# Down products of the 308-slot units with W2 stationary and turned back afterwards

### What is the reference?

```python
gates = softmax(xf @ Wg.T)                # xf: the layer-normed rows
topw, topi = top_k(gates, 2)
buf = zeros((E, C + 1, D)).at[e_ord, pos].add(xf[tok_ord])[:, :C]
h = gelu(einsum('ecd,edh->ech', buf, W1) + b1[:, None, :])
y = einsum('ech,ehd->ecd', h, W2) + b2[:, None, :]
out = einsum('tk,tkd->td', cw, y_tk)      # y of each token's two slots, weighted by its gates
x = x + out
```

### What does the change do?

In the third unit of each expert but the last (seven units), W2 becomes the stationary side and the 308 gelu columns the moving one: 48 products instead of 72, whose output has the 256 values on the partitions, in two banks. ScalarE takes them out of PSUM and adds b2, now also held as a column for each expert (one small load, two transposes and a copy at the start). TensorE turns them back with six transposes, in the next unit's up product before its third chunk; VectorE applies the gates half way through that unit's hidden values. The first pass of the loop over units is written out. GpSimd's code is the same.

```diff
@@ sync @@
-                    sp.wait_ge(y_summed, UT * UE * e + 1)
+                    sp.wait_ge(y_ready, UT * UE * e + 1)
@@ which units @@
+        def turned_down(u, last):
+            return u % UE == UE - 1 and not (last and u == BODY - 1)
+        def turned_before(it, u):
+            return u % UE == 0 and not (isinstance(it, int) and it == 0 and u == 0)
+        def turned_place(j):
+            return (ps_y[2][:, 0:D], ps_y[2][:, D:2 * D], ps_y[0][:, 0:D])[j]
@@ scalar, at the end of a step @@
+                if turned_down(u, last):
+                    here, N = 2 * it + u // UE, unit_cols(u)
+                    act.wait_ge(y_turned, upto(UT * here))
+                    for d in range(KD):
+                        act.wait_ge(down_made, UT * unit + (2, UT + 1)[d])
+                        act.sem_inc(act_waits, 1)
+                        act.activation(yT_sb[:, d, 0:N], ps_y[d][:, 0:N], ACT.Identity, bias=cols(b2T[:].rearrange("p e k -> p (e k)"), KD * here + d, 1)).then_inc(yT_made, 1)
@@ vector @@
+                def turned_outputs():
+                    e, p = 2 * it + u // UE - 1, (u - 1) % BODY
+                    dve.wait_ge(y_added, landed(UT * (unit - 2)))
+                    for j in range(UT):
+                        m = tile_rows(p, j)
+                        dve.wait_ge(y_turned, UT * e + j + 1)
+                        dve.sem_inc(dve_waits, 1)
+                        dve.tensor_scalar(y_out[0:m, p % 2, j], turned_place(j)[0:m], gate_of[0:m, p % 3, j:j + 1], None, ALU.mult).then_inc(y_ready, 1)
+
                 if not last or u + 1 < BODY:
-                    hidden_parts(it, u + 1)
+                    hidden_parts(it, u + 1, halfway=turned_outputs if turned_before(it, u) else None)
                 if not last or u + 2 < BODY:
                     input_low(it, u + 2)
+                if turned_down(u, last):
+                    return
@@ tensor @@
+            def turn_back(it, u):
+                e = 2 * it + (u // UE if u >= 0 else -1)
+                for d in range(KD):
+                    pe.wait_ge(yT_made, KD * e + d + 1)
+                for j in range(UT):
+                    m = tile_rows(u, j)
+                    for d in range(KD):
+                        ins = pe.transpose(turned_place(j)[0:m, d * P:(d + 1) * P], yT_sb[:, d, j * P:j * P + m], ident[:])
+                    ins.then_inc(y_turned, 1)
@@ tensor, in up @@
+                    if meanwhile and c == 2:
+                        meanwhile()
@@ tensor, in down @@
-                pe.wait_ge(y_summed, UT * unit + 1)
+                pe.wait_ge(y_ready, UT * unit + 1)
+                if turned_down(u, last):
+                    N = unit_cols(u)
+                    for d in range(KD):
+                        to, cut = ps_y[d][:, 0:N], slice(d * P, (d + 1) * P)
+                        for c in range(HC):
+                            if d == 0:
+                                pe.wait_ge(h_lo_made, HC * unit + c + 1)
+                            hi, lo = (h[u % 2][:, c, 0:N] for h in (h_hi, h_lo))
+                            pe.matmul(to, w2_hi[par][:, c, cut], hi, start=(c == 0), stop=False)
+                            pe.matmul(to, w2_lo[par][:, c, cut], hi, start=False, stop=False)
+                            ins = pe.matmul(to, w2_hi[par][:, c, cut], lo, start=False, stop=(c == HC - 1))
+                        ins.then_inc(down_made, (1, UT - 1)[d])
+                    return
@@ tensor, step3 @@
-                    up(it, u + 1)
+                    up(it, u + 1, meanwhile=(lambda: turn_back(it, u - 1)) if turned_before(it, u) else None)
```

More of the change, by code:

```diff
@@ L69, in xattn_moe, with tile_rows, unit_cols @@
     assert KD == 2 and PB == 4 and ST % UT == 0 and UE == 3 and KEYS == 64 and P < CD <= 2 * P and TILES % 2 == 0
+    def tile_rows(u, j):
+        return LAST if u % UE == UE - 1 and j == UT - 1 else P
+    def unit_cols(u):
+        return (UT - 1) * P + tile_rows(u, UT - 1)
     with ExitStack() as stack:
@@ L100, in xattn_moe @@
         b2_wide = sb("b2_wide", [P, 2, D])
+        b2_sb = sb("b2_sb", [E, D])
+        b2T = sb("b2T", [P, E, KD])
         gathered = sb("gathered", [P, 3, UT, ROW])
@@ L207, in xattn_moe @@
         y_sum = sb("y_sum", [P, UT, D])
+        yT_sb = sb("yT_sb", [P, KD, unit_cols(UE - 1)])
         y_out = sb("y_out", [P, 2, UT, D])
         ctx_in, wk_in, wq_in, wv_in = sem("ctx_in"), sem("wk_in"), sem("wq_in"), sem("wv_in")
-        bq_in, b1_in, wg_in = sem("bq_in"), sem("b1_in"), sem("wg_in")
+        bq_in, b1_in, wg_in, b2T_in = sem("bq_in"), sem("b1_in"), sem("wg_in"), sem("b2T_in")
         consts = sem("consts")
@@ L257, in xattn_moe @@
         down_made, y_summed, y_ready, y_added = sem("down_made"), sem("y_summed"), sem("y_ready"), sem("y_added")
+        yT_made, y_turned = sem("yT_made"), sem("y_turned")
         x_pairs = x.rearrange("b s d -> (b s) d").rearrange("(n t p) d -> n p t d", t=2, p=P)
@@ L294, in steps_of_part3 @@
         def steps_of_part3(eng, step):
-            with eng.Fori(0, UNITS // BODY - 1) as it:
+            for u in range(BODY):
+                step(0, u, False)
+            with eng.Fori(1, UNITS // BODY - 1) as it:
                 for u in range(BODY):
@@ L311, in count_cols @@
             return ps[:, at:at + CHOICES * CH] if late else ps[:, 0:at]
[L313 to L317, removed]
         def landed(tiles):
@@ L344, in _ @@
             load_x(0, 0)
+            sp.dma_start(b2_sb[:], b2).then_inc(b2T_in, 16)
             sp.dma_start(wv_sb[:, 0, 0:D], Wv[0:P, :]).then_inc(wv_in, 16)
@@ L700, in _ @@
             g_ps = bank[0][:, E * HC:E * HC + KD * E]
+            b2_ps = bank[0][:, E * HC + KD * E:E * HC + 2 * KD * E]
+            dve.tensor_copy(b2T[:].rearrange("p e k -> p k e"), b2_ps.rearrange("p (k e) -> p k e", k=KD))
             dve.tensor_copy(wgT[:], g_ps.rearrange("p (k e) -> p k e", k=KD)).then_inc(small_copied, 1)
@@ L997, in step3 @@
                     m, tile = tile_rows(u, j), UT * unit + j
+                    added = 2 * UT * (2 * it + u // UE) + UT * (u % UE) + j
                     dve.wait_ge(down_made, tile + 2)
                     dve.tensor_tensor(y_sum[0:m, j], ps_y[j][0:m, 0:D], b2_wide[0:m, par], ALU.add).then_inc(y_summed, 1)
-                    dve.wait_ge(y_summed, tile + 2)
+                    dve.wait_ge(y_summed, added + 2)
                     dve.tensor_scalar(y_out[0:m, u % 2, j], y_sum[0:m, j], gate_of[0:m, u % 3, j:j + 1], None, ALU.mult).then_inc(y_ready, 1)
@@ L1035, in _ @@
             for k in range(KD):
-                ins = pe.transpose(bank[0][:, E * HC + k * E:E * HC + (k + 1) * E], wg_mid[:, k * P:(k + 1) * P], ident[0:E, 0:E])
+                pe.transpose(bank[0][:, E * HC + k * E:E * HC + (k + 1) * E], wg_mid[:, k * P:(k + 1) * P], ident[0:E, 0:E])
+            pe.wait_ge(b2T_in, 16)
+            for k in range(KD):
+                ins = pe.transpose(bank[0][:, E * HC + (KD + k) * E:E * HC + (KD + k + 1) * E], b2_sb[:, k * P:(k + 1) * P], ident[0:E, 0:E])
             ins.then_inc(prep_pe, 1)
@@ L1174, in turn, with up @@
                 ins.then_inc(turned, 1)
-            def up(it, u, halfway=None):
+            def turn_back(it, u):
[7 more added lines that the diff above has]
+                    ins.then_inc(y_turned, 1)
+            def up(it, u, halfway=None, meanwhile=None):
                 unit, N, e, par = BODY * it + u, unit_cols(u), 2 * it + u // UE, (u // UE) % 2
@@ L1196, in up, with down @@
                     ins.then_inc(up_made, 1)
-            def down(it, u):
+            def down(it, u, last):
                 unit, e, par = BODY * it + u, 2 * it + u // UE, (u // UE) % 2
-                pe.wait_ge(y_summed, UT * unit + 1)
+                pe.wait_ge(y_ready, UT * unit + 1)
[12 more added lines that the diff above has]
+                    return
                 if u % UE == 0:
@@ L1220, in step3 @@
                 if not last or u + 1 < BODY:
-                    up(it, u + 1)
+                    up(it, u + 1, meanwhile=(lambda: turn_back(it, u - 1)) if turned_before(it, u) else None)
                 if not last or u + 2 < BODY:
                     turn(it, u + 2)
-                down(it, u)
+                down(it, u, last)
             steps_of_part3(pe, step3)
```

### What does the profiler show before the change?

The page is one execution under the profiler, slowest core; times in us unless marked ns, Lnnn a source line. Parts: engine busy times, 40 slices in busy tenths (PEclk is TensorE's granted clock), DMA queues, the critical chain, the costliest instruction groups (busy, mean ns, idle before and its releaser), DMA issues. The chain is left out here.

```text
span 593.0 us, 10955 instructions
## 1 busy us (share of the span) xinstructions
PE 516.6 (87%) x3437; PEld 478.1 (81%) x3437; DVE 421.2 (71%) x999; ACT 202.6 (34%) x452; POOL 326.0 (55%) x360
## 2 busy tenths in 40 slices
PE   4986774653999999999999999999999999999980
PEld 2765661323999999999989999999999999999980
DVE  6588789872766877667868768776778777887520
ACT  1145555311633343323433333433234332323200
POOL 8146655006346567565676665586656766543232
PEclk9998785555999999999999999999999999999995
DMA  6335553106212453324243333534242434221221
GB/s 180 128 108 180 158 182 126 38 0 227 56 26 37 115 130 45 112 37 119 40 117 86 76 58 88 128 45 110 37 118 40 125 61 96 32 24 18 28 28 21
DMA packets 40157, 50.11 MB, mean 85 GB/s; under 512 B 4528, under 2 KB 35864, under 8 KB 40128
## 3 DMA queue, kind: packets, MB, share of 16 engines
q0 software_dynamic: 13312, 18.05, 18.1%
q1 hardware_dynamic: 22592, 27.38, 14.2%
q10 hardware_dynamic: 4224, 4.33, 2.2%
HBM read 32.14 MB, written 17.60 MB: 84 GB/s over the span
## 5 line engine op out<-in xcount | busy, mean ns | idle before, releaser
L519 POOL DMA_INDIRECT out_dram<-y_out,unit_token x72 | 115.5, 1605 | 166.9 <-DVE y_out L1001 119.6
L633 ACT ACTIVATE h_f<-bank,b1T 128x384 f32<-128x384 f32 (+1 forms) x192 | 107.3, 561 | 261.8 <-PE bank L1195 195.8
L979 DVE CAST h_hi<-h_f 128x384 fp32r<-128x384 f32 (+1 forms) x192 | 132.6, 697 | 44.3 <-ACT h_f L633 42.1
L1211 PE MATMUL bank<-w_hi,h_hi 128*128 128x256 f32 (+1 forms) x576 | 163.5, 284 | 0.5 <-DVE y_sum L999 0.5
L1212 PE MATMUL bank<-w_lo,h_hi 128*128 128x256 f32 (+1 forms) x576 | 161.4, 280 | 0.0
L1213 PE MATMUL bank<-w_hi,h_lo 128*128 128x256 f32 (+1 forms) x576 | 161.2, 280 | 0.0
L1191 PE MATMUL bank<-in_hi,w_hi 128*128 128x384 f32 (+1 forms) x384 | 129.8, 338 | 9.8 <-POOL w_lo L471 6.0
L1192 PE MATMUL bank<-in_hi,w_lo 128*128 128x384 f32 (+1 forms) x384 | 127.1, 331 | 0.0
L1195 PE MATMUL bank<-in_lo,w_hi 128*128 128x384 f32 (+1 forms) x384 | 126.8, 330 | 0.0
L972 DVE TENSOR_TENSOR h_lo<-h_f,h_hi 128x384 fp32r<-128x384 f32 (+1 forms) x192 | 106.2, 563 | 0.0
L1211 PEld LDWEIGHTS bank<-w_hi,h_hi 128*128 128x128 f32 (+1 forms) x576 | 104.3, 181 | 1.2 <-DVE y_sum L999 0.7
(11 more groups left out here) (169 smaller groups left out, 519.8 us busy)
## 6 DMA issues: line engine op xcount, KB each, us to landing
w_raw<-in_L_ffn_W_dram SPq DMA_DIRECT2D x16, 1024.0 KB, 5.4
rows_scratch<-rows ACTq DMA_DIRECT2D x8, 528.0 KB, 3.0
x_sb<-in_x_dram SPq DMA_DIRECT2D x16, 256.0 KB, 2.9
out_dram<-x SPq DMA_DIRECT2D x16, 256.0 KB, 2.9
gathered<-rows_scratch,unit_token POOLq DMA_INDIRECT x72, 2.9
out_dram<-y_out,unit_token POOLq DMA_INDIRECT x72
b_wide<-in_L_ffn_b_dram SPq DMA_DIRECT2D x8, 128.0 KB, 5.3
wq_sb<-in_L_xattn_Wq_dram SPq DMA_DIRECT2D x1, 256.0 KB, 3.1
```

What stands on the lines that cost most here:

```text
L519: pool.indirect_dma_start(out[:, :], bass.IndirectOffsetOnAxis(ap=unit_token[0:n_rows, u, j:j + 1], axis=0), y_out[0:n_rows, u % 2, j, :], ...
L633: act.activation(h_f32[:, chunk % 3, 0:N], ps_up[chunk % 3][:, 0:N], ACT.Gelu, bias=cols(b1T, HC * e + c, 1)).then_inc(gelu_made, 1)
L979: dve.tensor_copy(h_hi[u % 2][:, c, 0:N], h_f32[:, chunk % 3, 0:N]).then_inc(h_hi_made, 1)
L1211: pe.matmul(to, hi, w2_hi[par][:, c, :], start=(c == 0), stop=False)
```

### What were the times without the change?

| | |
|---|---|
| Time, median of 3 runs (lowest to highest) | 595.05 us (594.19 to 596.32) |
| Profiled execution | 594.76 us, span 593.0 us |
| TensorE products busy | 516.6 us (87%), 3437 |
| Weight loads busy | 478.1 us (81%) |
| VectorE busy | 421.2 us (71%) |
| GpSimd busy | 326.0 us (55%) |
| ScalarE busy | 202.6 us (34%) |
| Down products, lines 1211 to 1213 | 163.5 + 161.4 + 161.2 us, 1728 |
| TensorE idle for GpSimd's low halves of W1 | 6.0 us in 6 waits |

### Did it help?

The edit cost 9.3% of the run time.

The changed kernel takes 650.80 us (median of 4 runs, 648.96 to 651.49); the kernel before took 595.52 us beside it. The ratio is 1.0926, with a 95% interval of 1.0895 to 1.0957. The span of the profiled execution grew from 593.0 to 647.2 us.

A forecast was written before the change was run, and what follows sets the result against it. TensorE was taken to set the time: 0.9 us saved per unit against a wait of 3.4 to 3.7 us, net about 2.7 us more for each of seven experts, 19 us in all, giving 614 us, range 603 to 624.

The forecast's parts named there:

- What sets the time: Expert stage: TensorE sets the time, its products following each other with almost no gap; GpSimd comes next.
- The saving: Down product of each 308-slot unit: 8.53 us becomes 7.1 plus 0.57 for six transposes, saving 0.9 us per unit, 6 in all.
- The wait for W2's low half: Before the next expert's down product: late outputs delay GpSimd's last two blocks to 383.6, so TensorE stands still 3.4 to 3.7 us.
- Nothing later gives it back: After the wait: later units keep their order and lags, so about 2.7 us per expert, 19 us in all, stays lost.
- VectorE's work off the path: Expert stage: ScalarE's additions of b2 and the fewer VectorE operations lie off the path; no size given.

### Why was the prediction wrong?

The main cause. The outputs of each 308-slot unit came to GpSimd about 10 us later against TensorE's work: the first scatter went from 2.1 us before the start of the next up product to 8.05 us behind it. GpSimd's fixed order puts weight blocks that TensorE needs behind that scatter, so TensorE waited 47.6 us in seven waits for the low half of W2. Late outputs with the old products, and nothing of the new ones, gave 658.96 us in one run, and the same waits (44.7 us). The new products with outputs about 4 us earlier and the two blocks ahead of the wait gave 595.36 us. So the new down product is not what cost 55 us; where its outputs are handed on is.

What was forecast: 614 us, in a range of 603 to 624; measured 650.8 us. The direction and the wait that brings it were right; the step that failed is the size of that wait, forecast at 3.4 to 3.7 us per expert and measured at 6.8, and with it the sum of 2.7 us more per expert, which was 7.4. Step by step:

- **What sets the time, right only in part.** The forecast had TensorE as the engine that sets the time, with almost no gap. But each expert of the kernel before held a wait of 0.4 to 1.3 us for W1's low half, so a saving on TensorE could already be lost in waiting there.
- **The saving, right.** The forecast had 0.9 us for each of seven units, from 8.53 us down to about 7.1 plus 0.57 for turning back. Measured: 6.95 to 6.96 us and 0.57 us.
- **The wait for W2's low half, right in kind and half in size.** The forecast had TensorE stand for 3.4 to 3.7 us per expert; it stood for 6.8 (47.6 in 7). Three terms of the sum were off by 3.3 us together. The first scatter was put 6.7 us behind the start of the up product and came at 8.05, since VectorE gates the outputs only when the fourth hidden chunk is through (401.95, 6.64 us behind) and the scatter starts 0.93 us after the first output. The two blocks were said to be done 7.5 us after the first scatter, as in the kernel before; it took 8.8, the first scatter itself taking 2.78 us instead of 1.59. And TensorE wanted them after 10.1 us, not 10.8, mostly because the old stretch used for the sum held a stall for a gelu (0.45 us) that was gone.
- **The clock behind the wait, missed.** The forecast took everything behind the wait at its old speed. The granted clock was 0.50 for 3 to 6 us, and the next down product took 10.0 to 11.4 us instead of 8.65. With products put into the wait it stayed at 1.00. The Trainium skill, in "TensorE: Matmul & The Clock Gate", section "What's actually happening", says that the array runs at 1.2 GHz when idle and at 2.4 GHz when busy; the trace agrees with its 0.50 and 1.00. The down product is longer by 1.3 to 2.8 us per expert. But with the clock held up by products put into the wait the kernel still took 645.50 us, some 5 us less, and the six experts between the first and the last took no less (370.0 against 369.1 us): TensorE waited for W1's low half instead. So the clock is not the whole cause of what stands behind the wait.
- **"Nothing later gives it back", true, but it hid a second way in which the late outputs cost time.** The delay went on along GpSimd's chain. With the W2 blocks out of the way the kernel still took 624.51 us, and TensorE waited 4.9 to 6.6 us in six of the seven experts for the last block of W1, which stands behind seven scatters in a row, each waiting for the one before to land. From the first scatter to the start of that block it took 30.25 us.
- **The rest.** The up product of the 308-slot unit took 8.0 to 8.3 us instead of 7.2 to 7.6 in four of seven experts, where it waited up to 1.3 us for the gelu, whose buffers VectorE frees. The forecast had called VectorE's work off the path. The stage of experts began 2.6 us later in the profiled execution. Why is open: in the variants that share the changed start it came 0.4 to 2.9 us later than in the kernel before.

Worked out from one expert, the terms are: saving -1.6 with a stretch of up product 0.2 shorter even with the turning back, wait +6.8, slower down product behind it +1.3, slower up product +1.1: 7.4 us, seven times, 52 us. Against the forecast of 2.7 us that is 3.2 us more for the wait and 2.4 us for what stands behind it, less 0.9 us of shorter products that the forecast did not have.

Why a sound form brings nothing even when mended: with the outputs earlier and the blocks first, an expert takes 53.98 us, against 53.86 us in the old form with the blocks first. The down product gives 1.6 us, from 8.59 to 6.96. The next up product with turning back takes 0.5 to 1.0 us more (9.0 to 9.5 against 8.5). Of the six experts behind the first, in three the up product of the 308-slot unit takes 8.3 us, with a wait for a gelu, against 7.3 to 7.7 in the old form; in the other three it takes 6.9 us, but TensorE then waits 2.0 to 2.7 us for W1's low half instead of 0.8 to 1.2. That wait ends through a chain from TensorE's own down product: VectorE adds b2 and gates the first tile, GpSimd scatters it, and only then makes W1's last block. GpSimd stood idle in it, 4.2 us in the kernel before and mostly 1.8 to 2.9 us in the mended form, until VectorE's outputs came. So at this place GpSimd did not set the pace; in the two experts looked at row by row VectorE did, coming without a gap above 0.3 us from the hidden values of the unit before, with a cast that took 2.77 us beside one of GpSimd's blocks. Whether the new form gains with VectorE's work made shorter or ordered otherwise was not tried.

### What carries over to other kernels?

When a change moves the moment at which a result is handed on, list what stands behind that hand-over in the consumer's program order, and who waits for those things; here a 10 us shift of a scatter that nobody waits for held back weight blocks that TensorE needs. A helper engine with idle time is no proof of slack: GpSimd was busy for 55% of the span, but its waits for outputs and for landings left its chain of work less room than the shift needed. A wait of some microseconds on TensorE can bring a slower clock behind it (the next down product took 10.0 to 11.4 us instead of 8.65); whether that adds to the total depends on what TensorE would wait for next, and here, with the clock held up, the kernel got only some 5 us faster.

### What did the runs show of the hardware?

- **The clock behind waits of different length.** Waits of 0.4 to 1.3 us in the kernel before left the clock at 1.00 over 200 to 550 us, and behind those of 6.6 to 7.0 us in the changed kernel it was at 0.50. In between, the length of the wait alone did not decide: with products put into the wait, waits of 1.8 and 2.4 us were followed by 2 us at 0.50 to 0.54 within the next 4 us, while with the outputs earlier waits of 2.6 us (blocks in the old order) and 2.7 us (blocks first) were followed by 1.00.
- **VectorE's operations stretch beside GpSimd's.** In the changed kernel a low half of 0.47 us took 2.87 us, with GpSimd's subtraction beginning within it (and in the kernel before a cast of some 0.3 us took 2.40):

```profile
364.47 2.87 DVE L1000 TENSOR_TENSOR h_lo<-h_f,h_hi 128x308 fp32r<-128x308 f32 x1
```

```profile
365.13 1.87 POOL L490 TENSOR_TENSOR w_lo<-w_raw,w_hi 128x512 fp32r<-128x512 f32 x1
```

```profile
368.03 0.41 PE L1248 MATMUL bank<-in_hi,w_hi 128*128 128x308 f32 x1 [1.27 <-ACT h_f L652]
```

  Right behind it TensorE waited 1.27 us for a gelu. The Trainium skill, in "GPSIMD Engine Reference", section "Specifications", says that GpSimd shares its SBUF interfaces with VectorE, with contention for VectorE operations with two SBUF inputs; this one has two, and the trace agrees.
- **A scatter beside a load waits longer.** Where the W2 load of 1 MB started behind the late block (412.29), the DMA share was 0.97 to 1.02 for 4 us. In the kernel with products in the wait, one scatter behind such a load waited 3.97 us for the one before to land. It is no matter of the late release: the kernel before has such a wait of 3.74 us, behind a load that brought the DMA share to 1.00 to 1.05 for 4 us, where most of its waits of this kind are 1.0 to 1.8 us.
